# Eight places for the 8-bit context, one coefficient operation per tile, and new engine orders in a gated attention block

## The edit

The 8-bit context of batch 0 gets a place for each of its eight pieces, laid over later buffers' space; batch 1 keeps two places. Pieces 1, 3 and 5 of batch 0 are centred by GpSimd, the others by VectorE as before. The coefficients of a tile of x come from one VectorE operation where there were three (the quantisation's scale is folded into the variance through `s1_sq`). All quantisations of x are on VectorE. The attention, its output and the base products are issued in halves, and all five lists have another order.

```diff
+        with nc.sbuf_tensor("early_u8", [P, K, D], U8) as early_u8:
+            pass
+        BY_POOL = (1, 3, 5)
+        def ctx_8bit(c):
+            return early_u8[:, c, :] if c < K else ctx_u8[:, c % 2, :]
...
             def quantise_ctx(c):
                 act.wait_ge(ctx_in[c % K], 16 * (c // K + 1))
-                if c >= 2:
-                    act.wait_ge(ctx_q_ready, c - 1)
-                nc.scalar.activation(ctx_u8[:, c % 2, :], ctx_raw(c), ...
+                if c >= K + 2:
+                    wait_centred(act, c - 2)
+                nc.scalar.activation(ctx_8bit(c), ctx_raw(c), ...
...
+            def centre_ctx(c):          # GpSimd
+                pool.wait_ge(ctx_u8_ready, c + 1)
+                nc.gpsimd.tensor_scalar(ctx_q[:, c, :], ctx_8bit(c), 1.0, -float(Q_MID), ALU.mult,
+                                        ALU.add).then_inc(ctx_q_pool, 1)
...
             def ln1_coef(t):
-                nc.vector.tensor_scalar(q_scale[:, t:t + 1], rstd[:, t:t + 1], inv_s[:, 0:1], None, ALU.mult)
-                nc.vector.tensor_scalar(q_mean[:, t:t + 1], rstd[:, t:t + 1], mv[:, t, 0:1], neg_inv[:, :],
-                                        ALU.mult, ALU.mult).then_inc(coef_step, 1)
-                dve.wait_ge(coef_step, t + 1)
-                nc.vector.tensor_scalar(q_bias[:, t:t + 1], q_mean[:, t:t + 1], par[:, Z1:Z1 + 1], None,
-                                        ALU.add).then_inc(coef_ready, 1)
+                    nc.vector.scalar_tensor_tensor(out=q_bias[:, t:t + 1], in0=mv[:, t, 0:1],
+                                                   scalar=rstd[:, t:t + 1], in1=par[:, Z1:Z1 + 1], op0=ALU.mult,
+                                                   op1=ALU.subtract).then_inc(coef_ready, 1)
```

More of the change, by code:

```diff
@@ L165, in gated_block @@
         x_corrected = sem("x_corrected")
-        p1_done = sem("p1_done")
+        att_done = [sem(f"att_done{t}") for t in range(T)]
+        q_parts = sem("q_parts")
         x1_done = sem("x1_done")
@@ L206, in gated_block, with parts_until, wait_centred @@
         W_PIECES = NH * W_HALF
-        STATS = [i + first for b in range(B) for first in (b * TB, T + b * TB) for i in range(TB)]
+        STATS = [0, 1, 2, 3, 5, T + 0, 4, T + 1, T + 2, T + 3, 6, 7, T + 4, T + 5, T + 6, T + 7]
+        POWERS = [0, 1, 2, 3, T + 0, 4, 5, T + 1, T + 2, T + 3, 6, 7, T + 4, T + 5, T + 6, T + 7]
+        X_BY_ACT = ()
         nth = {i: n for n, i in enumerate(STATS)}
+        powered = {i: n for n, i in enumerate(POWERS)}
+        def parts_until(t, h):
+            return 2 * sum(i % TB in q_tiles for i in range(t)) + (h + 1 if t % TB in q_tiles else 0)
         def ctx_raw(c):
             return w_land[:, c, :] if c < K else raw[:, c % 4, :]
+        BY_POOL = (1, 3, 5)
+        def wait_centred(eng, c):
+            eng.wait_ge(ctx_q_ready, c + 1 - sum(i <= c for i in BY_POOL))
+            if any(i <= c for i in BY_POOL):
+                eng.wait_ge(ctx_q_pool, sum(i <= c for i in BY_POOL))
+        def ctx_8bit(c):
+            return early_u8[:, c, :] if c < K else ctx_u8[:, c % 2, :]
         def piece_raw(i):
@@ L274, in _ @@
             load_ctx(7)
[L275 to L279, removed]
-            load_x(4)
-            load_x(5)
+            load_piece(11)
+            load_piece(9)
+            load_piece(0)
+            load_x(5)
+            load_piece(1)
+            load_piece(2)
+            load_piece(4)
+            load_piece(10)
+            load_piece(3)
+            load_x(4)
+            load_ctx(9)
+            load_piece(5)
+            load_piece(6)
+            load_piece(7)
+            load_bias()
+            load_ctx(8)
+            load_ctx(10)
+            load_piece(8)
+            load_ctx(13)
+            load_ctx(11)
+            load_ctx(12)
             load_x(6)
-            load_ctx(12)
-            load_ctx(13)
+            load_ctx(15)
             load_ctx(14)
-            load_ctx(15)
             store(0, 0)
             store(0, 1)
+            store(1, 0)
             load_x(7)
-            for t in range(1, T):
-                for n in range(NH):
-                    store(t, n)
+            store(1, 1)
+            store(2, 0)
+            store(2, 1)
+            store(3, 0)
+            store(3, 1)
+            store(4, 0)
+            store(4, 1)
+            store(5, 0)
+            store(5, 1)
+            store(6, 0)
+            store(6, 1)
+            store(7, 0)
+            store(7, 1)
             sp.wait_ge(out_done, 16 * NH * XS)
@@ L418, in xt_high, with correction @@
                                      tr[h][:, :].rearrange("p (k r) -> p k r", r=P), ACT.Copy).then_inc(xt_hi_ready, 1)
-            def correction(b):
+            def correction(b, n):
                 if b == 0:
                     act.wait_ge(gsteps, 6)
[L424 to L429, removed]
+                else:
+                    act.wait_ge(x_corrected, TB * b)
+                act.wait_ge(c_ps, NH * b + n + 1)
+                nc.scalar.activation(corr[:, n * 512:(n + 1) * 512], pair[n][:, :], ACT.Copy,
+                                     scale=gain[:, 1:2]).then_inc(corr_ready, 1)
             def scaled_bias():
@@ L459, in _ @@
             quantise_ctx(7)
-            quantise_x(3)
+            centre_x(2)
+            piece_high(0)
             centre_x(3)
-            correction(0)
-            piece_high(0)
+            correction(0, 0)
+            correction(0, 1)
             piece_high(1)
             piece_high(2)
-            normalised(0)
+            piece_high(3)
+            piece_high(4)
+            normalised(0, 0)
             xt_high(0, 0)
-            piece_high(3)
+            piece_high(5)
+            normalised(0, 1)
@@ L469, in _ @@
+            piece_high(6)
             xt_high(0, 1)
-            piece_high(4)
-            piece_high(5)
-            normalised(1)
-            xt_high(1, 0)
+            piece_high(7)
+            quantise_ctx(8)
+            normalised(1, 0)
+            piece_high(8)
+            normalised(1, 1)
+            xt_high(1, 0)
+            centre_ctx(8)
+            piece_high(9)
+            piece_high(10)
+            quantise_ctx(9)
+            normalised(2, 0)
             xt_high(1, 1)
-            piece_high(6)
@@ L504, in _ @@
             centre_ctx(13)
[L505 to L511 removed]
+            quantise_ctx(14)
+            quantise_ctx(15)
+            centre_ctx(14)
+            centre_x(5)
+            centre_ctx(15)
+            centre_x(6)
+            correction(1, 0)
+            correction(1, 1)
             centre_x(7)
[L513 removed]
@@ L528, in _, with statistics @@
         def _(dve):
-            def statistics(i, t):
+            def statistics(i, t, scaled=False):
                 for h in range(NH):
@@ L598, in attention_out @@
                     dve.wait_ge(x_corrected, t + 1)
[L599 to L603, removed]
+                dve.wait_ge(att_done[t], n + 1)
+                sl = x_sb[:, t % XS, n * 512:(n + 1) * 512]
+                nc.vector.scalar_tensor_tensor(out=sl, in0=attend_acc(t)[n][:, :], scalar=gain[:, 0:1], in1=sl,
+                                               op0=ALU.mult, op1=ALU.add).then_inc(x1_done, 1)
             def ln2_stats(t):
@@ L620, in ln2_norm, with query_part @@
                                         ALU.subtract, ALU.mult).then_inc(xhat_ready, NH)
+            def query_part(t, h):
+                dve.wait_ge(xt_hi_ready, 2 * t + h + 1)
+                lo, hi = q_cols[t % TB]
+                half = tr[h][:, :].rearrange("p (k r) -> p k r", r=P)
+                nc.vector.reduce_sum(q_part[:, q_tiles.index(t % TB), h * HB:(h + 1) * HB], half[:, :, lo:hi],
+                                     AX_X).then_inc(q_parts, 1)
             def xt_low(t, h):
@@ L730, in _ @@
             ln2_coef(1)
-            attention_out(3)
+            row_constant(2)
+            attention_out(2, 1)
             correct_x(2)
+            xt_low(1, 0)
+            row_constant(3)
             ln2_stats(2)
-            xt_low(1, 0)
+            query_part(1, 0)
+            ln2_coef(2)
+            attention_out(3, 0)
+            attention_out(3, 1)
+            query_part(1, 1)
+            correct_x(3)
             xt_low(1, 1)
-            ln2_coef(2)
-            correct_x(3)
@@ L751, in _ @@
             ln1_coef(5)
             ln1_stats(6)
+            router_scores(0)
+            softmax(0)
+            route_copy(0)
+            routed_t(0)
+            final(0, 0)
+            quantise_x(5)
+            final(0, 1)
+            transposed_xq(4)
+            ln1_coef(6)
+            row_constant(4)
+            final(1, 0)
             sum_ctx(9)
-            final(0, 0)
-            final(0, 1)
-            ln1_coef(6)
+            quantise_x(6)
             sum_ctx(10)
-            final(1, 0)
+            sum_ctx(11)
@@ L759, in _ @@
             final(1, 1)
-            transposed_xq(4)
-            sum_ctx(11)
```

(225 more changed lines are left out.)

297 lines of the change are left out of this document (157 added, 140 removed).

## The program it belongs to

```python
def fake_quant(x, scale, zp):
    s = scale.reshape(()); z = zp.reshape(())
    q = jnp.clip(jnp.round(x / s + z), 0, 255)
    return (q - z) * s

# x (2, 512, 1024), ctx_4096 (2, 1024, 1024)
x = x + tanh(g_xattn[0]) * matmul(fake_quant(layernorm(x), s1, z1), fake_quant(ctx_4096, s2, z2))
h = layernorm(x)
routing = softmax(h[:, 179:511].mean(axis=1) @ router_W.T + router_b)     # 8 experts
t = einsum('bsd,erd->bser', h, A)                                       # rank 16
lora = einsum('bser,eor,be->bso', t, B, routing) * 2.0
x = x + tanh(g_ffn[0]) * (h @ W.T + b + lora)
```

## The kernel as it stood

| what | value |
|---|---|
| time, median of 3 runs | 184.11 us (184.09 to 184.19) |
| the profiled execution's own time, its span | 184.07 us, 182.0 us |
| PE busy | 161.9 us (89%) |
| DVE busy | 112.6 us (62%) |
| ACT busy | 73.3 us (40%) |
| POOL busy | 57.8 us (32%) |

### Profiler output for the unedited kernel

The page is one execution under the profiler, slowest core; times in us unless marked ns, Lnnn a source line. Parts: engine busy times, 40 slices in busy tenths (PEclk is TensorE's granted clock), DMA queues, the critical chain, the costliest instruction groups (busy, mean ns, idle before and its releaser), DMA issues.

```text
span 182.0 us, 2176 instructions
## 1 busy us (share of the span) xinstructions
PE 161.9 (89%) x790; PEld 116.7 (64%) x790; DVE 112.6 (62%) x223; ACT 73.3 (40%) x92; POOL 57.8 (32%) x48
## 2 busy tenths in 40 slices
PE   0066989987999999999998999999999999999992
PEld 0023434446888777687786844568887788888881
DVE  1798587999989480999374969998840415011011
ACT  3277669493647599999907000203310000000000
POOL 2112020599399864197020001619600000000000
PEclk9999999996999999999999999999999999999999
DMA  4999769999800036446110030000000001410111
GB/s 109 398 413 413 281 199 304 357 271 401 325 0 2 4 115 207 139 139 211 58 58 0 2 112 7 0 0 0 0 4 0 0 0 62 172 58 10 47 58 58
DMA packets 10619, 22.71 MB, mean 125 GB/s; under 512 B 2034, under 2 KB 3058, under 8 KB 10610
## 3 DMA queue, kind: packets, MB, share of 16 engines
q1 hardware_dynamic: 10610, 22.58, 34.8%
HBM read 18.39 MB, written 4.19 MB: 124 GB/s over the span
## 4 chain that ended last, share of the span: by engine, by line
PE 59%; DVE 23%; POOL 9%; issue 3%; DMA 2%; ACT 2%; SPq 0%; DVEq 0%; ACTq 0%; POOLq 0%
PE acc L891 14%; PE acc L893 13%; PE acc L892 13%; POOL w_lo L318 6%; PE acc L856 6%; DVE stats L532 5%; DVE x_sb L589 3%; POOL rstd L313 3%; DVE x_sb L602 3%; DMA x_sb<-x 2%; PE tr L886 2%; PE acc L831 2%; PE t_ps L891 2%; PE t_ps L893 2%; PE t_ps L892 2%
## 5 line engine op out<-in xcount | busy, mean ns | idle before, releaser
L891 PE MATMUL acc<-w_hi,xt_hi 128*128 128x512 f32 x104 | 42.0, 404 | 0.0
L893 PE MATMUL acc<-w_hi,xt_lo 128*128 128x512 f32 x104 | 40.6, 391 | 0.0
L892 PE MATMUL acc<-w_lo,xt_hi 128*128 128x512 f32 x104 | 40.5, 390 | 0.0
L313 POOL TENSOR_TENSOR rstd<-var_eps,neg_half 128x1 f32<-128x1 f32 x16 | 11.0, 689 | 68.5 <-DVE var_eps L536 68.5
L674 DVE SCALAR_TENSOR_TENSOR x_sb<-acc,th,x_sb 128x512 f32<-128x512 f32 x16 | 11.5, 746 | 27.6 <-PE acc L893 27.6
L417 ACT ACTIVATE xt_hi<-tr 128x512 fp32r<-128x512 f32 x16 | 9.0, 595 | 36.4 <-PE tr L886 36.3
L893 PEld LDWEIGHTS acc<-w_hi,xt_lo 128*128 128x128 f32 x104 | 19.5, 188 | 4.3
L891 PEld LDWEIGHTS acc<-w_hi,xt_hi 128*128 128x128 f32 x104 | 19.5, 188 | 4.0 <-issue 0.2
L892 PEld LDWEIGHTS acc<-w_lo,xt_hi 128*128 128x128 f32 x104 | 19.6, 188 | 3.7
L326 POOL TENSOR_TENSOR x_sb<-x_sb,gbias 128x1024 f32<-128x1024 f32 x8 | 19.9, 2504 | 5.0 <-DVE xhat L619 4.9
L532 DVE BATCH_NORM_STATS2 stats<-x_sb 128x6 f32<-128x512 f32 x32 | 20.5, 682 | 1.7 <-DMA x_sb<-x 1.2
(11 more groups left out here) (97 smaller groups left out, 246.9 us busy)
## 6 DMA issues: line engine op xcount, KB each, us to landing
x_sb<-x SPq DMA_DIRECT2D x8, 512.0 KB, 8.6
w_land<-ctx SPq DMA_DIRECT2D x8, 512.0 KB, 9.7
w_land<-w_t SPq DMA_DIRECT2D x8, 512.0 KB, 7.6
raw<-ctx SPq DMA_DIRECT2D x8, 512.0 KB, 4.4
out<-x_sb SPq DMA_DIRECT2D x16, 256.0 KB, 2.1
a_land<-a_t SPq DMA_DIRECT2D x2, 256.0 KB, 9.0
b_land<-b_t SPq DMA_DIRECT2D x2, 256.0 KB, 7.6
gbias<-bias SPq DMA_DIRECT2D x1, 512.0 KB, 6.0
```

The source lines that it names most:

```text
L313: nc.gpsimd.tensor_tensor(rstd[:, i:i + 1], var_eps[:, i:i + 1], neg_half[:, :], ALU.pow).then_inc(rstd_ready, 1)
L891: nc.tensor.matmul(dst, lhs_hi, rhs_hi, start=first, stop=False)
L892: nc.tensor.matmul(dst, lhs_hi, rhs_lo, start=False, stop=False)
L893: return nc.tensor.matmul(dst, lhs_lo, rhs_hi, start=False, stop=last)
```

## On the chip

Run time went down by 3.4%.

The changed kernel takes 177.84 us (median of 4 runs, 177.77 to 178.20) against 184.15 us: ratio 0.9658, 95% interval 0.9641 to 0.9675, 6.3 us less. Its profiled execution, the longest of the four, took 178.20 us, with a span of 176.2 us.

What follows compares the result with a forecast made beforehand. The prediction took the loss to lie before about 45 us, where VectorE sets TensorE's pace. 184.1 us less 3.5 us (earlier start) and 1.5 us (less waiting and low clock) gave 179.1 us, between 175.5 and 182.8 us.

Steps and rivals of the forecast that it cites:

- What bounds the kernel: TensorE works without a break from about 45 us; the loss lies ahead of that, where VectorE sets the pace.
- The start: Up to the first base products (37.83 us before): they come about 3.5 us sooner, less than half of 8.1 us.
- three centrings off VectorE: Ahead of the base products: VectorE loses three context centrings of 0.61 us each, 1.8 us.
- The waits for the powers: VectorE's wait for GpSimd between a tile's statistics and coefficients, 2.1 us three times over, filled with other work.
- the 8.1 us that the forecast added up: 1.8 us of centrings plus 3 x 2.1 us of waits; less than half counted, as transfers and single x buffer limit it.
- Less waiting afterwards: After the first base products: with more products ready, another 1.5 us of TensorE's wait and low clock saved.
- batch 1 was said to stay as it is: Batch 1 and the tail after the last product: no change in time claimed.
- The sum: Whole kernel: 184.1 - 3.5 - 1.5 = 179.1 us.
- The other side: TensorE waits three times for weights' low parts, 2.85 us each, clock drops: near 186.5 us; slower by over 0.2%: 0.12.

Runs made afterwards that it cites:

- the kernel whose base products started first: Changed kernel with TensorE's and ScalarE's lists of batch 0's base products put back to the old order, loads, VectorE and GpSimd lists new: 194.49 us, ratio 1.0578.

## Review

### Why the prediction was right, and where its terms were off

**Main cause.** The new orders of the engines' lists and loads, as a set, with the quantisations of x all on VectorE, keep TensorE fed: with the same 154.27 us of work (its products and transposes at their undisturbed spacing) it was idle or slowed for 7.27 us instead of 13.99 us between its first and last product. With the new lists and none of the three named parts (two places for the 8-bit context, all centring on VectorE, three coefficient operations) the kernel took 178.78 us, 5.3 us less than before; with the three parts and the old lists 182.93 us, 1.2 us less. TensorE's order and the other lists are worth something only together: TensorE's old order of the base products with all other lists new took 183.73 us, TensorE's new order with the other lists old (but for two weights' high parts moved) 190.26 us. The experiments do not divide the gain further among the lists of ScalarE, VectorE, GpSimd and the loads.

**What bounds the kernel: right.** It was said that TensorE works without a break from about 45 us on and that the loss lies ahead of it, where VectorE sets the pace. In the kernel before, about 11.3 of the 13.99 us of idle or slowed time lie before 45 us. But VectorE did not set the pace alone: up to 28 us it stood 2.1 us for context pieces that ScalarE had not yet quantised.

**The start, forecast 3.5 us sooner: right in size, half wrong in its reason.** The first base product, of the normalised x with W, came 2.9 us sooner (37.83 to 34.94 us). The reason given was three centrings off VectorE (1.8 us), fewer small operations, and other work put into the waits for GpSimd's powers. The last centring did come 5.0 us sooner (27.5 to 22.5 us), but with the three parts undone it still ended at 23.0 us: in the profiled executions 4.5 us come from the new lists and 0.5 us from the three parts.

The waits for the powers were mis-sized. The forecast took 2.1 us between a tile's statistics and its transposed copy for a wait, three times over. In the kernel before those 2.1 us held five small operations of VectorE's own and a centring, and VectorE was idle in them for 0.44 us. Up to 28 us it waited for the powers 0.9 us in all, and 2.1 us for ScalarE:

```profile
24.53 0.68 DVE L568 TENSOR_SCALAR ctx_q<-ctx_u 128x1024 f16<-128x1024 uint8 x1
...
25.65 0.21 DVE L546 TENSOR_SCALAR q_scale<-rstd,inv_s 128x1 f32<-128x1 f32 x1 [0.44 <-POOL rstd L313]
```

```profile
DVE ctx_q L568 <- ACT ctx_u L390: 2.1, 2, 1.8
...
DVE q_scale L546 <- POOL rstd L313: 0.9, 2, 0.4
```

With the new lists and the three parts undone, VectorE waited for no power and 0.5 us for ScalarE up to 28 us. From 5 us to the last centring it was idle for 1.4 us in place of 4.0 us, and had 16.6 us of work in place of 18.5 us, mainly because a transposed copy and the fourth tile's coefficients come behind that centring and three small operations ahead of the first statistics. So of the 8.1 us that the forecast added up (1.8 us of centrings and 6.3 us of waits for the powers), most of the 6.3 us was not there, and that 3.5 us came near the measured 2.9 us is in part luck. The transfers then held the rest back, as was said: ScalarE waited 2.12 us for a weight piece ahead of the first normalisation. VectorE's list has the statistics of another tile ahead of the first correction as well.

**Less waiting afterwards, forecast 1.5 us: the term that was mis-sized.** From the first base product to the last product the idle or slowed time fell from 6.19 to 2.80 us; with 0.44 us of attention moved behind the start, 2.95 us of time. Two things were missed. From the first base product to 45 us alone the loss fell by about 1.9 us (3.5 to 1.6 us): the kernel before waited for the low part of x and then ran eight products at 0.40 us in place of 0.23 us, and the new order has products of the other column half to do instead. And batch 1 was said to stay as it is, but the 0.8 us that TensorE had lost at 98 us ahead of the transposes of tile 7 went too. That tile is quantised and centred later than before (by 101.5 us in place of 98.7 us); TensorE's new list has other products first and transposes it at 104.4 us.

**The sum.** 3.5 + 1.5 = 5.0 us were forecast, 6.3 us measured; the traces show 2.9 + 2.95 = 5.84 us.

**The other side.** The way to a slower kernel that was named, near 186.5 us, was that the second powers come behind weights' low parts and TensorE waits for these. In the changed kernel the profile shows no wait of TensorE for a weight's low part. Waits for weights do come where the lists do not match: with TensorE's new order on the old lists it waited for weights' high and low parts (3.0 us by the profile's count, 4.6 us with a wait that the profile puts down to the low part of x), and 2.3 us for a tile of x that ScalarE centres; the kernel took 190.26 us.

**What the parts cost again.** In the changed kernel TensorE loses 1.09 us at 36 to 38 us for the second half of a normalised tile. With the three parts undone, in the profiled execution, the base products started 2.0 us later, at 36.97 us, and this loss was not there: about half of that head start was spent waiting. Another 1.61 us are lost at 66 to 68 us for the routing, whose scores wait on VectorE behind the statistics of tile 6. By the traces this loss is a cost of the fused coefficient operation: it began 0.51 us after a GpSimd addition, ended with it, and took 2.35 us in place of 0.21 us, and those 2.1 us held up the statistics. With three operations per tile, during the same addition, each took 0.2 to 0.3 us and TensorE did not wait for the routing. No run has the fused operation alone undone, so what it costs in the kernel's time is not measured. Both losses fit the small worth of the parts on the new lists, 0.9 us (178.78 against 177.84 us, with intervals that overlap); the other executions with the parts undone were up to 1.6 us longer than the profiled one and left no trace, so it is not settled.

### What to carry to other kernels

Where a bound engine has fixed work, count that work from its undisturbed rows and add up what is left, stretch by stretch: here 13.99 against 7.27 us, while its busy share hardly moved (89 to 90%). Lists of engines that work in order are one schedule: change what an engine asks for and when the others deliver it together, since half of such a change cost up to 6 us where the whole gave 6.3 us. An earlier start of a stage is worth only what the next waits do not take back: the kernel whose base products started first (34.01 us) was the slowest, 7.75 us of it for a wait in a later stage. Fusing small operations can add a wait: the fused one was held up 2.1 us by GpSimd where the three that it replaced were not.

### What the runs showed of the hardware

**VectorE and GpSimd can shut each other out of SBUF.** The correction of x on VectorE has two inputs in SBUF. With no GpSimd work ahead of it, it takes 1.27 to 1.29 us; when a GpSimd subtraction (2.36 us alone) has begun first, it waits that one out. In the kernel before and the changed one:

```profile
34.62 2.36 POOL L318 TENSOR_TENSOR w_lo<-w_land,w_hi 128x1024 fp32r<-128x1024 f32 x1
...
35.70 2.36 DVE L589 SCALAR_TENSOR_TENSOR x_sb<-x_sb,row_corr,corr 128x1024 f32<-128x1024 f32 x1
...
36.94 3.38 POOL L318 TENSOR_TENSOR w_lo<-w_land,w_hi 128x1024 fp32r<-128x1024 f32 x1
```

```profile
40.23 2.40 POOL L374 TENSOR_TENSOR w_lo<-w_land,w_hi 128x1024 fp32r<-128x1024 f32 x1
...
41.93 1.79 DVE L654 SCALAR_TENSOR_TENSOR x_sb<-x_sb,row_corr,corr 128x1024 f32<-128x1024 f32 x1
```

The first subtraction ends at 36.98 us, 1.28 us after the correction began, and 1.28 + 1.08 = 2.36 us; in the second kernel it ends 0.70 us after, and 0.70 + 1.09 = 1.79 us. In the kernel with the three parts undone it is 2.32 + 1.07 = 3.39 us. A small operation is held up in the same way: the fused coefficient operation on 128 x 1 values, 0.21 us alone, took 2.35 us during a GpSimd addition and ended 0.01 us after it, while three operations with one tensor input each were not held up (0.20, 0.26 and 0.21 us). Not every operation with one tensor input goes free: the routing's 1 x 128 row took 0.88 us in place of 0.27 us behind the next addition, and ended 0.08 us after it. The other way round the subtraction that starts during a correction grows: 3.38 us above, and 3.01 us where it began 0.78 us before the correction's end. The Trainium skill ("SBUF — State Buffer", section "Who interferes with whom") says that a VectorE instruction with two SBUF inputs and a GpSimd one that reads SBUF hold the shared ports in turn, the first to start for the whole of its instruction. The sums above agree. All eight corrections took 13.1 us before and 10.8 us after.

**TensorE's clock.** In the kernel before, after waits of 0.23 and 1.45 us the eight products from 41.87 us on took 3.17 us up to the next row, 0.40 us each in place of 0.23 us, and the mean granted clock was 0.74 in that window and 0.92 in the next, so part of the time it was at the lower of its two levels, 1.2 GHz, and else at 2.4 GHz. In the changed kernel, after a wait of 0.93 us, it stayed at 1.00. The Trainium skill ("TensorE: Matmul & The Clock Gate", section "What's actually happening") says that the lower level is the default and that activity releases it; both traces agree as far as they go.

**A centring on GpSimd** (128 x 1024, 8 bits to f16) took 1.04 us twice and 1.39 us once, against 0.68 us on VectorE.
